# Casting steps at other places in the early stages, and expert sums between the evacuations of the shared stage, in a transformer layer on eight cores

**Profile.** How to read it: one execution, slowest core, us unless ns; L and a number is a source line. 1 busy time by engine, 2 the same in 40 slices (tenths; PEclk the granted TensorE clock), 3 DMA queues, 4 the chain that set the end, 5 groups by cost and what they waited for, 6 DMA issues and landing times.

```text
span 3078.6 us, 34838 instructions; the slowest of 8 cores (3020.8 to 3078.6 us)
## 1 busy us (share of the span) xinstructions
PE 2681.7 (87%) x13610; PEld 1252.9 (41%) x13610; DVE 694.2 (23%) x1146; ACT 412.5 (13%) x631; POOL 409.9 (13%) x476
## 2 busy tenths in 40 slices
PE   2999989987999957989797999999938878788887
PEld 1444444433344423434343555555413333333443
DVE  3330230111101102222232222222201111234433
ACT  2442111000000001111110111111101111000000
POOL 1000110000000000000003333333212221011111
PEclk9999999998999988999898999999969998899998
DMA  9866799899699998899845726545279888544444
GB/s 216 208 140 106 101 138 130 138 144 150 120 147 117 119 133 153 142 177 155 195 164 206 276 57 265 161 161 161 75 236 285 285 241 255 174 172 171 160 180 164
DMA packets 107441, 521.70 MB, mean 169 GB/s; under 512 B 36242, under 2 KB 44690, under 8 KB 76050
## 3 DMA queue, kind: packets, MB, share of 16 engines
q0 software_dynamic: 58752, 322.56, 53.8%
q1 hardware_dynamic: 39316, 188.53, 18.1%
q10 hardware_dynamic: 9216, 8.39, 0.8%
HBM read 925.40 MB, written 210.51 MB: 369 GB/s over the span
## 4 chain that ended last, share of the span: by engine, by line
PE 68%; DMA 22%; another core or an unknown queue 4%; DVE 2%; DVEq 2%; issue 1%; SPq 0%; ACT 0%; ACTq 0%; POOL 0%; POOLq 0%
PE ps L481 24%; PE ps L510 7%; PE ps L331 7%; PE ps L399 7%; DMA acc_d<-xt 7%; PE ps L351 5%; DMA wch<-w_v 5%; PE ps L377 4%; PE ps L438 3%; PE ps L414 3%; PE ps L527 3%; DMA wdn<-dn_d,didx 3%; DMA wch<-w_q 2%; PE ps L461 2%; DMA aTl<-aT_d 2%
## 5 line engine op out<-in xcount | busy, mean ns | idle before, releaser
L481 PE MATMUL ps<-wgu,hT 128*128 128x512 bf16 x2496 | 555.8, 381 | 20.5 <-DMA wgu<-gu_d,widx 17.1
L510 PE MATMUL ps<-wdn,aTl 128*128 128x512 bf16 x1248 | 287.2, 394 | 89.3 <-DMA wdn<-dn_d,didx 51.8
L481 PEld LDWEIGHTS ps<-wgu,hT 128*128 128x128 bf16 x2496 | 241.9, 98 | 300.6 <-issue 27.0
L438 PE MATMUL ps<-vv,pT 128*128 128x512 bf16 x1024 | 232.1, 388 | 85.6 <-DVE xt L751 84.8
L377 PE MATMUL ps<-wout,wch 128*128 128x512 bf16 x1024 | 228.7, 387 | 32.2 <-DMA wch<-w_v 32.2
L414 PE MATMUL ps<-kT,qb 128*128 128x512 bf16 x1024 | 230.5, 384 | 8.7 <-ACTq L925 3.6
L351 PE MATMUL ps<-xnT,wch 128*128 128x512 bf16 x1024 | 228.0, 385 | 8.6 <-DMA wch<-w_q 8.6
L331 PE MATMUL ps<-xnT,wk 128*128 128x512 bf16 x1024 | 227.2, 384 | 7.3 <-ACT xnT L846 7.3
L481 PE MATMUL ps<-sgu,hT 128*128 128x512 bf16 x1024 | 231.3, 382 | 1.8 <-DVE hT L771 1.8
L510 PEld LDWEIGHTS ps<-wdn,aTl 128*128 128x128 bf16 x1248 | 125.1, 101 | 251.0 <-issue 115.7
L781 DVE TENSOR_TENSOR ab<-sil,ps 128x512 bf16<-128x512 bf16 x110 | 75.6, 687 | 663.4 <-PE ps L481 636.0
(11 more groups left out here) (128 smaller groups left out, 1600.1 us busy)
## 6 DMA issues: line engine op xcount, KB each, us to landing
gu_d<-w_gu POOLq DMA_DIRECT2D x64, 1024.0 KB, 32.4
y_d<-yb SPq DMA_DIRECT2D x39, 1024.0 KB
dn_d<-w_dn POOLq DMA_DIRECT2D x32, 1024.0 KB, 26.2
xch<-x SPq DMA_DIRECT2D x16, 1024.0 KB, 21.3
xt<-x SPq DMA_DIRECT2D x16, 1024.0 KB, 13.2
acc_d<-xt SPq DMA_DIRECT2D x16, 1024.0 KB, 13.8
acct<-acc_d SPq DMA_DIRECT2D x16, 1024.0 KB, 5.0
out<-acct SPq DMA_DIRECT2D x16, 1024.0 KB, 4.8
```

The source lines that it names most:

```text
L438: last = te.matmul(ps[6 + n % 2][:, :], pT[i % 2][:, kc * 128:(kc + 1) * 128], vv[:, kc * D + oc * 512:kc * D + (oc + 1) * 512], start=(kc ...
L481: last = te.matmul(ps[j][:, :], hT[n % 2][:, dc * 128:(dc + 1) * 128], w[:, dc * 512:(dc + 1) * 512], start=(dc == 0), stop=(dc == ND - 1))
L510: last = te.matmul(ps[n % 4][:, :], aTl[r % 4][:, fc * 128:(fc + 1) * 128], wdn[b][:, (oc // 2) * 8192 + fc * 1024 + (oc % 2) * 512: (oc / ...
```

**Starting point.**

| | us |
|---|---|
| median of 3 runs | 3088.63 (3085.05 to 3395.66) |
| the profiled execution | 3080.49, span 3078.6 on the slowest core |
| spans of the eight cores | 3020.8 to 3078.6 |
| TensorE busy | 2681.7 (87%), mean granted clock 0.944 |
| VectorE, ScalarE, GpSimd busy | 694.2, 412.5, 409.9 |
| DMA queue q0, GpSimd's | 322.56 MB, 53.8% of 16 engines |

**Computes.**

```python
xn = layernorm(x)
qkv = xn @ w_qkv.T + b_qkv; q, k, v = split(qkv, 3)
attn = softmax(q @ k.T / sqrt(2048)) @ v @ w_out.T + b_out
h = xn * rsqrt(mean(xn * xn) + 1e-6) * rms_weight
topv, topi = top_k(softmax(h @ router_w), 2)     # 8 experts, topv normalised
moe = sum over the two chosen experts e: w_e * (silu(h @ w_gate[e]) * (h @ w_up[e])) @ w_down[e]
sh  = (silu(h @ sw_gate) * (h @ sw_up)) @ sw_down
out = x + attn + moe + sh
```

**Modification.** GpSimd's casting steps are issued at other points: 17 instead of 8 in the K projection, in the loop over the weight chunks one for every chunk but 4, 6, 8 and 10, 20 instead of 24 in V, and the remaining 34 in attention. In the shared stage `combine` is split: `expert_sum` adds one weighted expert row, `shared_add` empties the four down groups. The two expert sums of the tile before now follow each one half of `hT_evac` of the next tile, ahead of the second `a_mul`.

```diff
--- before.py
+++ after.py
@@ -762,8 +762,8 @@
                     pv_out(i - 1)
             pv_out(NT - 1)
 
-            def hT_evac(n):
-                for half in range(2):
+            def hT_evac(n, halves=(0, 1)):
+                for half in halves:
                     i = TR_AT[("x", n, half)]
                     ve.wait_ge(s_tr, i + 1)
                     if n >= 2:
@@ -798,14 +798,17 @@
                         ve.wait_ge(s_yst[r % 3], 16 * (r // 3))
                     ve.tensor_copy(yb[r % 3][:, oc * 512:(oc + 1) * 512], ps[n % 4][:, :]).then_inc(s_ded, 1)
 
-            def combine(t):
+            def expert_sum(t, k):
                 a = acct[t % 2]
-                ve.wait_ge(s_acl[t % 2], 16 * (t // 2 + 1))
-                for k in range(2):
-                    ve.wait_ge(s_yg[k], 16 * (t + 1))
-                    ve.scalar_tensor_tensor(a[:, :], yg[k][:, :], w12[:, k * 16 + t:k * 16 + t + 1], a[:, :],
-                                            op0=ALU.mult, op1=ALU.add)
-                    ve.drain().then_inc(s_c[k], 1)
+                if k == 0:
+                    ve.wait_ge(s_acl[t % 2], 16 * (t // 2 + 1))
+                ve.wait_ge(s_yg[k], 16 * (t + 1))
+                ve.scalar_tensor_tensor(a[:, :], yg[k][:, :], w12[:, k * 16 + t:k * 16 + t + 1], a[:, :],
+                                        op0=ALU.mult, op1=ALU.add)
+                ve.drain().then_inc(s_c[k], 1)
+
+            def shared_add(t):
+                a = acct[t % 2]
                 for oc in range(4):
                     n = 4 * t + oc
                     ve.wait_ge(s_sd, n + 1)
@@ -817,12 +820,17 @@
             hT_evac(NS)
             for t in range(NT):
                 a_mul(NS + t, 0)
-                if t + 1 < NT:
-                    hT_evac(NS + t + 1)
+                for k in range(2):
+                    if t + 1 < NT:
+                        hT_evac(NS + t + 1, (k,))
+                    if t:
+                        expert_sum(t - 1, k)
                 a_mul(NS + t, 1)
                 if t:
-                    combine(t - 1)
-            combine(NT - 1)
+                    shared_add(t - 1)
+            for k in range(2):
+                expert_sum(NT - 1, k)
+            shared_add(NT - 1)
 
         @block.scalar
         def _(sc):
@@ -995,8 +1003,8 @@
             gp.dma_start(out=bvb[:, :], in_=i_bv).then_inc(s_bv, 16)
             for c in range(3):
                 chunk(c)
-            for g in (16, 24, 32, 40, 48, 52, 56, 60):
-                gp.wait_ge(s_mm, g + 1)
+            for k in range(17):
+                gp.wait_ge(s_mm, 14 + (k * 49) // 17)
                 stage_step(1)
             for c in range(3, 32):
                 if c == 4:
@@ -1015,16 +1023,14 @@
                     gp.wait_ge(s_idx, 1)
                     for o in range(13, ND):
                         gp.dma_start(out=wout[:, o * D:(o + 1) * D], in_=i_wo[o, :, :]).then_inc(s_wo2, 16)
-                if c < 14 or c > 16:
-                    stage_step(1)
-                if c > 16 and c % 3 == 0:
+                if c not in (4, 6, 8, 10):
                     stage_step(1)
             for tc in range(NT):
                 gp.wait_ge(s_vmm, tc + 1)
-                stage_step(1 + tc % 2)
+                stage_step(1 + (tc % 4 == 3))
             for i in range(13):
                 gp.wait_ge(s_smm, 4 * i + 1)
-                while done[0] < 96 and done[0] < 63 + 33 * (i + 1) // 13:
+                while done[0] < 96 and done[0] < 62 + 34 * (i + 1) // 13:
                     stage_step(1)
             assert done[0] == 96, done[0]
```

**Estimate beforehand.** The prediction took TensorE to set the end, by its own work or by what it waits for. From 3088 us it counted -75 (shared stage), -20, -20 and +15 (casting steps): 2988 us, range 2940 to 3032.

**Outcome.** Run time went down by 3.1%.

The changed kernel runs at 0.9688 of the time before (95% interval 0.9635 to 0.9742): 2991.08 and 2983.64 us against 3076.81 to 3088.63 us. The ratio leaves out executions in which the cores of one die ran at a lower clock; the plain median of all four, 3060.72 us, holds two of those.

The account below looks back on a forecast made before the run.

Parts of the forecast that it names:

- The expert sums cost about 5 us a tile: Shared stage: TensorE loses 3.7 + 1.7 us a tile to VectorE's sums; 15 tiles give about 75 us back.
- The sums fit while TensorE does two gate/up groups: Shared stage: VectorE's 9 us of work against about 8.5 us until gate/up ends; excess fits under the first down group.
- Nine more steps fit into K's free DMA time: K projection: 68 us of free DMA time is what nine steps need; 15 us of new waits there and at first Q chunks.
- Five steps fewer in the weight product: Output-weight product, 15 casting steps instead of 20: removes some 20 of the 32.2 us TensorE waits for w_v.
- Three steps fewer over V and attention: V and attention: three casting steps fewer (22 us) remove some 20 of 84.8 us of waiting behind the attention stores.
- Together the casting steps give 25 us: K to attention: the casting steps' terms in the forecast sum, -20, -20 and +15 us.
- K overflows and everything comes back as TensorE waits: K projection, strongest way to no gain: nine steps' 68 us return as waits, 3081 us; within 2% had chance 0.12.

**Why the prediction was right, and where a term was off.**

The main cause of the measured outcome is the shared stage. In the kernel before, VectorE ran two expert sums of 2.35 us each between the last gate/up product of a tile and the emptying of the down products of the tile before, and TensorE, with two PSUM buffers for these, stood still. With the sums moved ahead of the second half product and the casting steps left where they were, TensorE's wait for the buffers fell from 50.9 to 1.0 us and the stage from 436.3 to 356.6 us, the same 356.6 us as in the whole change. With the casting steps moved and the sums left, the stage kept 434.7 us.

- *The expert sums cost about 5 us a tile, of which 3.7 are waiting and the rest a slower down product; 75 us in all.* Right: 79.7 us. A tile's period is now 22.06 us (from the transposes at 2738.89 to those at 2760.95), and was 27.21 (from the first gate/up groups at 2681.76 to those at 2708.97), and the stage's granted clock rose from 0.93 to 0.99. Counting the slow groups after the pause was needed: the wait alone would have given 51 us. Before the change TensorE stood still for 3.66 us between the halves of a tile's down product; the half ahead of the pause ran at a granted clock of 1.00 and took 3.62 us, the half behind it took 5.30, and from 2841 to 2844 us, within it, the granted clock was 0.50, that is 1.2 GHz. The Trainium skill ("TensorE: Matmul & The Clock Gate", section "What's actually happening") names 1.2 GHz as the clock of an idle array, which this agrees with.
- *The sums fit while TensorE does two gate/up groups.* Right, though both sizes were too large: 9 us of work against 8.5 us were forecast, with the excess under the first down group, and it became 7.8 us against 8.0. VectorE had finished both sums 0.2 us before TensorE ended the fourth group.
- *Nine more steps fit into K's free DMA time, and cost 15 us there and at the first Q chunks.* This term was mis-sized: K became 50.6 us longer, and Q waited for nothing. Free time of the DMA engines was taken for free time of the stage. K's stores to DRAM landed later behind the casts, ScalarE waited 43 to 75 us for their buffers, and the layer norm of the next tiles stood behind that in ScalarE's order. With twelve store buffers instead of eight, that wait fell to at most 25.5 us and K to 276.4 us, but ScalarE then stood 24 to 56 us at the issue of stores, so the larger part of the 50.6 us was not removed. The lower clock is a small part: on core 2 TensorE's waits in K rose from 7.6 to 53.7 us, its matmuls and transposes only from 237 to 243 us.
- *Five steps fewer in the weight product give back 20 of 32.2 us of waiting for w_v, the V weights.* Too small: the stage lost 39.3 us. The wait went to 0.4 us, and the products themselves became faster, the granted clock being 1.00 instead of 0.95 once the pauses were gone. Q, for which no gain was counted, lost 12.0 us; its wait of 8.6 us for the weights went too.
- *Three steps fewer over V and attention give 20 us, out of 84.8 us of waiting behind the attention stores.* Too large, and the wait was misread: attention lost 9.2 us by the medians, and 11.3 with the casting steps alone. Of the 84.8 us, 52.6 were one wait for VectorE, which itself stood 66.7 us until the load of the bias row landed, and the rest went with loads of x tiles. The bias load is issued as V ends, and with four steps fewer in V the wait behind it fell from 51.6 to 26.8 us; but the wait for query loads rose from 3.1 to 13.1 (medians over the cores). Attention also varied by 10 us with nothing changed in it, so this size is uncertain.
- *Together the casting steps give 25 us.* About right, by luck, since the errors cancel: +50.6 for +15, -51.3 for -20, -9.2 for -20. Alone they brought the end forward by 23 us (medians over the cores of one profile each), and the pairs of profiles put it between 11 and 33; the size stays that uncertain.
- *K overflows and everything comes back as TensorE waits.* K did overflow by 50 us, but what it took over was saved later: with the nine steps taken out of K and put into V, attention grew from 538.8 to 615.9 us, 42 us of it behind that same bias load, and the kernel took 3016 to 3019 us, some 30 more than with them in K.

**What to carry to other kernels.**

Look for long work of an in-order engine that stands between a product and the emptying of its PSUM buffer, and move it to where that engine idles; count the pause and the slower products after it. Free DMA share in a stage is not free time: ask which engine there waits for the landing of a store, and what stands behind it in its order. Here nine background transfers cost 50 us in one place and 77 in another, so compare stages by what one more of them lengthens, not by their free share. When a wait is put down to another engine, read what that engine waited for: here the wait for VectorE was the landing of one load.

**What the runs showed of the hardware that was not expected.**

The issue of a DMA is not always short. On ScalarE's queue a K store took 0.33 us to issue (median), but with twelve store buffers and 17 casting steps in the stage the longest on each of the eight cores was 18.8 to 32.6 us, and on one core the engine stood 31.18 us behind an issue of 31.64. With eight buffers, for which ScalarE waits first, the longest was 3.6 to 7.9 us. The Trainium skill ("DMA: Bandwidth & Descriptors", section "Issuing engines are not separate DMA queues") says that transfers of all issuing engines share the same 16 DMA engines and interleave. The trace agrees: with 17 casts in K in place of 8, K's stores landed after a median of 7.3 to 12.9 us on the eight cores instead of 4.7 to 6.0. The section also calls the time to initiate a DMA usually small beside the DMA itself; here it was so for most stores and not for those.

A casting step is not worth the same DMA time everywhere: moving nine of them took 79 us of busy DMA time out of K and put 118 us into V and attention, about 9 and 13 us a step, on the slowest core of either kernel. Nor do the steps run where they are issued: of 29 issued in V's 223 us, 19 landed in V, about one every 10 us, though the DMA share left 23% free with 20 steps.
